# Attention scores with high and low parts stacked on the rows of a group, in place of masked fp32 copies

### What is the reference?

```python
q = rope((layernorm(x) @ Wq).reshape(b, n, 32, 8), pos)
k, v = split(ctx @ Wkv, 2)             # 32 heads of 8; k = rope(k, pos)
logits = einsum('bqhd,bkhd->bhqk', q, k) / sqrt(8)
w = softmax(logits)
attn = einsum('bhqk,bkhd->bqhd', w, v)
x = x + tanh(g) * (attn.reshape(b, n, 256) @ Wout + bout)
```

### Which lines change?

Queries and keys are split in a rounded high part and the low rest. A head's 8 elements are stored four times on the 32 rows of a group: keys as high, low, high, low, queries as high, high, low, low, so that one rounded (F32R) matmul sums all four products, one head at a time (256 columns). GpSimd splits the keys, lays them out through DRAM and rounds them. For the queries, ScalarE and VectorE split, TensorE spreads the rows by a 0/1 matrix, and ScalarE copies the result. The heads lie in another order on the groups. The projection's banks, the order of the first scores, and the semaphores of the second expert stage's weights change as well (five loads share one, two share another).

```diff
+            for un in range(2):  # in keys_pool, after rope
+                g.tensor_copy(k_hi[:, un, :].bitcast(F32R), kT[:, un, :])
+                g.tensor_tensor(k_lo[:, un, :], kT[:, un, :], k_hi[:, un, :], ALU.subtract)
+            for copy, part in enumerate([k_hi, k_lo, k_hi, k_lo]):
+                g.dma_start(keys_d[:, :, copy, :].rearrange("u p n -> p u n"), part[:, :, :])
+            g.dma_start(keys_in.rearrange("p (u s) n -> p u s n", u=2),
+                        keys_d.rearrange("u (s q) i n -> (q i) u s n", s=4))
+            for s in range(8):
+                g.tensor_copy(keys[:, s, :], keys_in[:, s, :])
...
+            def spread_out(th, un):
+                k = 2 * th + un
+                pe.wait_ge(T["q_lo"], k + 1)
+                for s in range(4):
+                    if s >= 2:
+                        pe.wait_ge(T["queries"], 4 * k + s - 1)
+                    for part, q in enumerate([q_hi, q_lo]):
+                        mm = nc.tensor.matmul(ps[:, query_bank(un, s % 2), :], group(spread, s)[:, part, :],
+                                              group(q, s)[:, un, th * 512:(th + 1) * 512], start=(part == 0), stop=(part == 1))
+                    mm.then_inc(T["E"], 1)
...
             def A(s, r):
-                nc.tensor.matmul(ps[:, ring_bank(n), :], group(qT, r)[:, un, q0:q0 + P],
-                                 group(km, r)[:, un, b, 2 * jp:2 * jp + 2, :].rearrange("p j k -> p (j k)"),
-                                 start=True, stop=True).then_inc(T["A"], 1)
+                for jj in range(2):
+                    heads = 4 * un + 2 * jp + jj
+                    mm = nc.tensor.matmul(ps[:, ring_bank(n), jj * SEQ:(jj + 1) * SEQ], group(queries, r)[:, heads, q0:q0 + P],
+                                          group(keys, r)[:, heads, b * SEQ:(b + 1) * SEQ], start=(jj == 0), stop=True,
+                                          skip_group_check=True)
+                mm.then_inc(T["A"], 1)
...
             def B(s, half, scores):
-                    nc.tensor.matmul(ps[:, score_bank(m), :], group(kT, r)[:, un, k0:k0 + P],
-                                     group(qm, r)[:, un, b, 2 * jp:2 * jp + 2, :].rearrange("p j q -> p (j q)"),
-                                     start=True, stop=False, skip_group_check=True)
+                    for jj in range(2):
+                        heads = 4 * un + 2 * jp + jj
+                        nc.tensor.matmul(ps[:, score_bank(m), jj * SEQ:(jj + 1) * SEQ], group(keys, r)[:, heads, k0:k0 + P],
+                                         group(queries, r)[:, heads, b * SEQ:(b + 1) * SEQ],
+                                         start=(jj == 0), stop=False, skip_group_check=True)
...
             project(0, 0)
             project(0, 1)
+            spread_out(0, 0)
+            first_scores(0)
             project(1, 0)
-            for s in range(4):
-                for r in range(4):
-                    A(s, r)
-                if s == 0:
-                    project(1, 1)
+            spread_out(0, 1)
+            first_scores(1)
+            spread_out(1, 0)
+            project(1, 1)
+            first_scores(2)
+            spread_out(1, 1)
+            first_scores(3)
...
         def att_act(act):
-                    for j in range(4):
-                        nc.scalar.activation(qm[:, un, 2 * th:2 * th + 2, j, :], src, ACT.Copy,
-                                             scale=marks[:, j:j + 1]).then_inc(T["qm"], 1)
+            def high(th, un):
+                nc.scalar.copy(q_hi[:, un, at], qT[:, un, at]).then_inc(T["q_hi"], 1)
+            def queries_in(th, un, sets):
+                for s in sets:
+                    act.wait_ge(T["E"], 4 * (2 * th + un) + s + 1)
+                    nc.scalar.copy(queries[:, 4 * un + s, th * 512:(th + 1) * 512], ps[:, query_bank(un, s % 2), :])
...
             def rope(th, un):
+                v.tensor_tensor(q_lo[:, un, at], qT[:, un, at], q_hi[:, un, at].bitcast(F32), ALU.subtract)
```

More of the change, by code:

```diff
@@ L30 @@
 SLOT_TILES = 2 * TOK // P + EXPERTS - 1
+Q_AT = 4096
+KEYS_AT = 2 * 32 * 256 // 2 + 2 * TOK
 TWO_PI = 2.0 * np.pi
@@ L64, in constants @@
             marks[p, 4 + p % 2] = 1.0
-    return {"marks": marks, "ident": ident, "rows": rows, "before": before, "freq": freq, "lower": lower, "numbers": numbers}
+    spread = np.zeros((P, 2, P), np.float32)
+    for k in range(P):
+        for copy in range(4):
+            spread[k, copy // 2, 4 * (k % 32) + copy] = 1.0
+    return {"spread": spread, "marks": marks, "ident": ident, "rows": rows, "before": before, "freq": freq, "lower": lower, "numbers": numbers}
 def program(nc, a, out):
@@ L112, in program @@
             w2_in = [one_by_one.enter_context(nc.sbuf_tensor(f"w2_in{e}", [P, 2, 2 * F1], F32)) for e in range(EXPERTS)]
+        with (nc.sbuf_tensor("in_front_of_q", [P, Q_AT], F32), nc.sbuf_tensor("q_lo", [P, 2, TOK], F32R) as q_lo,
+              nc.sbuf_tensor("in_front_of_keys", [P, KEYS_AT - Q_AT - 4 * TOK], F32),
+              nc.sbuf_tensor("q_hi", [P, 2, TOK], F32R) as q_hi,
+              nc.sbuf_tensor("keys", [P, 8, TOK], F32R) as keys,
+              nc.sbuf_tensor("v9_place", [P, NT * HEADS * (HD + 1)], F32),
+              nc.sbuf_tensor("queries", [P, 8, TOK], F32R) as queries):
+            pass
         arena = sb("arena", [P, ARENA])
@@ L190, in ln_pool, with ln_pe @@
             nc.gpsimd.tensor_tensor(rstd[:, :], vareps[:, :], minushalf[:, :], ALU.pow).then_inc(L["rstd"], 1)
-        def ln_pe(pe, n):
+        def ln_pe(pe, n, first_bank=0):
             for th in range(2):
@@ L197, in ln_pe, with ln_act @@
                     for q in range(4):
-                        mm = nc.tensor.transpose(ps[:, 2 * th + c, q * P:(q + 1) * P],
+                        mm = nc.tensor.transpose(ps[:, first_bank + 2 * th + c, q * P:(q + 1) * P],
                                                  xn[:, 4 * th + q, c * P:(c + 1) * P], ident[:, :])
                     mm.then_inc(L["xnT_ps"], 1)
-        def ln_act(act, n):
+        def ln_act(act, n, first_bank=0):
             for th in range(2):
@@ L205, in ln_act @@
                     act.wait_ge(L["xnT_ps"], 4 * (n - 1) + 2 * th + c + 1)
-                    nc.scalar.copy(xnT[:, c, th * 512:(th + 1) * 512], ps[:, 2 * th + c, :]).then_inc(L["xnT"], 1)
+                    nc.scalar.copy(xnT[:, c, th * 512:(th + 1) * 512], ps[:, first_bank + 2 * th + c, :]).then_inc(L["xnT"], 1)
         sbs = Region()
@@ L705, in moe0_sp @@
                 load_down(e, e)
+            sp.dma_start(spread_in, a["spread"]).then_inc(T["marks"], 16)
             with sp.Fori(0, EXPERTS // 2 - 1) as i:
@@ L810, in moe0_dve @@
             dve.wait_ge(M["acc"], 8 + 8 * EXPERTS)
-        r1 = Region(4096)
+        r1 = Region(Q_AT)
         qT = r1("qT", [P, 2, TOK])
@@ L823, in program @@
         kT = r1("kT", [P, 2, TOK])
-        km = r1("km", [P, 2, BATCH, 4, SEQ])
+        assert r1.used == KEYS_AT
+        keys_in = r1("keys_in", [P, 8, TOK])
+        spread_in = keys_in[:, 0, 0:2 * P].rearrange("p (a b) -> p a b", a=2)
         v9 = r1("v9", [P, NT, HEADS, HD + 1])
         raw = r1("raw", [P, 2, 2, TOK])
-        r1 = Region(r1.used - 4 * TOK)
-        qm = r1("qm", [P, 2, BATCH, 4, SEQ])
+        k_hi = r1("k_hi", [P, 2, TOK])
+        k_lo = r1("k_lo", [P, 2, TOK])
         mx = r1("mx", [P, 2, 16, 2])
@@ L838, in program @@
         marks = sb("marks", [P, 6])
+        spread = sb("spread", [P, 2, P], F32R)
+        keys_d = nc.dram_tensor("keys_d", [2, P, 4, TOK], F32, kind="Internal").ap()
         bout = pair_gt[0:1, 0:4, :].rearrange("p t e -> p (t e)")
@@ L844, in program @@
         AHEAD = 5
-        T = {n: sem("att_" + n) for n in ["ang", "red", "sin", "w", "sw", "proj", "rope", "marks", "km", "qm", "v9",
+        T = {n: sem("att_" + n) for n in ["ang", "red", "sin", "w", "sw", "proj", "rope", "marks", "km", "q_hi", "q_lo", "E", "queries", "kd", "v9",
                     "A", "ring", "split", "mp", "B", "exp", "pv", "o", "recip", "aT_ps", "aT",
@@ L942, in keys_pool @@
             g = nc.gpsimd
-            pool.wait_ge(T["marks"], 16)
+            pool.wait_ge(T["marks"], 32)
             pool.wait_ge(M["dn"], 3)
@@ L948, in keys_pool @@
                 g.tensor_copy(pick[:, s, :], marks[:, 4 + s:5 + s].to_broadcast([P, P])).then_inc(T["kp"], 1)
+            g.tensor_copy(spread.rearrange("p a b -> p (a b)"), spread_in.rearrange("p a b -> p (a b)")).then_inc(T["kp"], 1)
             g.memset(v9[:, :, :, HD:HD + 1].rearrange("p t h d -> p (t h) d"), 1.0).then_inc(T["v9"], 1)
@@ L955, in keys_pool @@
                 g.tensor_tensor(rb, rb, sin[:, :], ALU.mult).then_inc(T["kp"], 1)
-                pool.wait_ge(T["kp"], 3 + 3 * un + 2)
+                pool.wait_ge(T["kp"], 4 + 5 * un + 2)
                 g.tensor_tensor(kT[:, un, :], ra, rb, ALU.add).then_inc(T["kp"], 1)
-            for un in range(2):
-                pool.wait_ge(T["kp"], 3 + 3 * un + 3)
```

(111 more changed lines are left out.)

### What did one profiled run look like?

The page is one execution under the profiler, slowest core; times in us unless marked ns, Lnnn a source line. Parts: engine busy times, 40 slices in busy tenths (PEclk is TensorE's granted clock), DMA queues, the critical chain, the costliest instruction groups (busy, mean ns, idle before and its releaser), DMA issues.

```text
span 758.8 us, 11550 instructions
## 1 busy us (share of the span) xinstructions
PE 636.4 (84%) x3928; PEld 427.4 (56%) x3929; DVE 499.0 (66%) x889; ACT 320.1 (42%) x490; POOL 172.5 (23%) x115
## 2 busy tenths in 40 slices
PE   6557766689989999949799999999725999999983
PEld 4122222237778888844333333334425999999972
DVE  4999999975876556645657777731465775444435
ACT  3634444458323334305145555554122664444430
POOL 0637567630293000000000000000002233323210
PEclk9768999988999999988769999999856999999995
DMA  5000000002011111010000000001853655555505
GB/s 145 0 0 0 0 0 0 1 20 90 3 42 41 41 41 55 1 52 5 0 1 2 1 1 2 2 1 39 282 189 98 222 190 189 204 207 207 193 29 166
DMA packets 33993, 52.42 MB, mean 69 GB/s; under 512 B 4710, under 2 KB 26464, under 8 KB 33952
## 3 DMA queue, kind: packets, MB, share of 16 engines
q1 hardware_dynamic: 30088, 45.85, 18.4%
q0 software_dynamic: 2208, 6.03, 2.2%
q10 hardware_dynamic: 1664, 0.11, 0.2%
HBM read 46.87 MB, written 5.11 MB: 69 GB/s over the span
## 4 chain that ended last, share of the span: by engine, by line
PE 68%; DVE 17%; POOL 5%; issue 5%; ACT 2%; DMA 1%; DVEq 0%; POOLq 0%; SPq 0%; ACTq 0%
PE ps L1573 11%; PE ps L1044 10%; PE ps L724 10%; PE ps L1585 9%; PE ps L736 7%; POOL arena_high L454 5%; PE ps L1065 5%; DVE arena_high L329 4%; PE ps L1051 2%; PE ps L1007 2%; PE ps L1077 1%; PE ps L400 1%; PE ps L1021 1%; DVE h_r L685 1%; PE ps L1132 1%
## 5 line engine op out<-in xcount | busy, mean ns | idle before, releaser
L1197 DVE TENSOR_REDUCE arena<-ps 128x2 f32<-128x512 f32 x128 | 82.1, 686 | 38.0 <-PE ps L1021 38.0
L1158 ACT ACTIVATE arena_high<-ps 128x512 f32<-128x512 f32 x128 | 69.5, 594 | 71.7 <-PE ps L1051 69.9
L724 PE MATMUL ps<-xr,gu_r 128*128 128x512 f32 x384 | 92.1, 396 | 1.0 <-DVE gu_r L650 0.7
L400 PE MATMUL ps<-arena_high,ident 128*128 128x512 f32 x128 | 67.7, 654 | 30.0 <-POOL arena_high L454 30.0
L1573 PE MATMUL ps<-arena_high,w_in 128*128 128x128 f32 x736 | 88.0, 279 | 0.9 <-ACT arena_high L1642 0.9
L1044 PE MATMUL ps<-arena 32*128 32x512 f32 x256 | 86.3, 669 | 1.6 <-ACT arena_high L1158 1.1
L1573 PEld LDWEIGHTS ps<-arena_high,w_in 128*128 128x128 f32 x736 | 86.1, 195 | 1.6 <-ACT arena_high L1642 1.6
L454 POOL TENSOR_TENSOR arena_high<-arena_high,arena 128x1024 f32<-128x1024 f32 x32 | 74.5, 2348 | 42.7 <-PE ps L400 18.5
L724 PEld LDWEIGHTS ps<-xr,gu_r 128*128 128x128 f32 x384 | 72.2, 191 | 16.1 <-DVE gu_r L650 0.8
L1021 PE MATMUL ps<-arena 32*128 32x512 f32 x256 | 78.7, 700 | 2.6 <-DVE arena L1197 2.2
L190 POOL TENSOR_TENSOR rstd<-vareps,minushalf 128x8 f32<-128x8 f32 x4 | 7.0, 1762 | 318.9 <-DVE vareps L180 318.9
(11 more groups left out here) (272 smaller groups left out, 1065.4 us busy)
## 6 DMA issues: line engine op xcount, KB each, us to landing
w_in<-in_L_ffn_w SPq DMA_DIRECT2D x31, 1024.0 KB, 5.0
arena<-in_L_ffn_Wg SPq DMA_DIRECT2D x8, 256.0 KB, 3.1
arena<-in_L_ffn_Wu SPq DMA_DIRECT2D x8, 256.0 KB, 3.7
arena<-in_L_ffn_Wd SPq DMA_DIRECT2D x8, 256.0 KB, 2.8
X<-in_x SPq DMA_DIRECT2D x1, 1024.0 KB, 9.4
xn_d<-xn SPq DMA_DIRECT2D x1, 1024.0 KB, 5.5
xn<-y_d SPq DMA_DIRECT2D x2, 512.0 KB, 4.4
xnT<-y_d SPq DMA_DIRECT2D x2, 512.0 KB, 6.3
```

The source lines that it names most:

```text
L400: mm = nc.tensor.matmul(ps[:, 4 + 2 * e + th, :], ident[:, :], hC[:, e, th * 512:(th + 1) * 512], start=False, stop=False, skip_group_chec ...
L724: mm = nc.tensor.matmul(ps[:, 2 * f + g, :], gu_r[:, slot, wp, g, c, f * P:(f + 1) * P], xr[:, xp, c, th * 512:(th + 1) * 512], start=(c = ...
L1158: nc.scalar.activation(probs[:, o % 2, kc, k // 2, k % 2, :, :].rearrange("p j q -> p (j q)"), ps[:, score_bank(m), :], ACT.Exp, scale=flo ...
L1197: v.tensor_reduce(out, ps[:, ring_bank(n), :].rearrange("p (j k) -> p j k", j=2), AX.X, ALU.max, negate=True).then_inc(T["ring"], 1)
```

### How fast was the old version?

| | us |
|---|---|
| median of 3 runs | 766.34 (755.49 to 767.07) |
| profiled execution, its span | 760.59, 758.8 |
| TensorE busy | 636.4 (84%) |
| VectorE busy | 499.0 (66%) |
| ScalarE busy | 320.1 (42%) |
| GpSimd busy | 172.5 (23%) |

### Faster or slower?

The edit saved 3.6% of the run time.

The changed kernel takes 731.92 us (median of four runs, 730.42 to 735.32), against 760.91 us before (755.45 to 767.07): ratio 0.964, interval 0.957 to 0.971. The profiled spans are 729.8 and 758.8 us, 29.0 us apart.

| stage | before | after | difference |
|---|---|---|---|
| to the first expert stage's first matmul | 187.0 | 186.4 | -0.6 |
| first expert stage, to the scaling of its normed result | 153.8 | 149.6 | -4.2 |
| start of the attention, to the first step | 35.4 | 46.5 | +11.1 |
| loop of 32 steps and the last outputs | 148.9 | 111.3 | -37.5 |
| from there to the second expert stage's first matmul | 54.1 | 56.5 | +2.4 |

What follows compares the result with a forecast made beforehand. TensorE was taken to pace the attention loop: 0.7 us times 32 steps saves 23 us, a longer start costs 8, net 15 us off and a little more for scatter: 749 us, 8 in 10 between 735 and 766.

Steps and rivals of the forecast that it cites:

- The score half of a step: Attention loop, four fp32 score matmuls of 512 columns, twice a step: from 0.97 to 0.50 us, saving about 0.9 us.
- TensorE's own step: Attention loop: TensorE's time for one of 32 steps, 4.27 us before, left at 3.35 us by the shorter scores.
- VectorE's share: Attention loop: VectorE, busy 15.51 of 20 us, needs 3.3 us of each step, unchanged by the edit.
- The allowance for two near engines: Attention loop: TensorE and VectorE so near, with a four-bank ring between them, make the step 3.55 us.
- The start: Before the loop: copies, rounding, subtraction and spreading precede each quarter's scores, about 4 us each, half hidden; adds 8 us.
- The feared other side: Attention loop: 256-column weight loads take as long as their matmuls, step near 4.1 us; with longer start 770 us.

### Why was the prediction right in direction and too small?

The main cause of the gain is the rounded matmul type in place of fp32 in both kinds of scores (queries by keys for the maxima, keys by queries for the exponentials) at once. With both read as fp32 again and all else of the change kept, four steps went back from 12.99 to 17.20 us, the loop of 32 steps from 111.3 to 144.5 us, and the kernel took 766.8 us instead of 731.9.

1. **Direction and mechanism: right.** The forecast was that TensorE's fp32 scores pace the loop, that rounding them shortens it, and that a longer start takes some back: 15 us net and a little for scatter, 749 us, reckoned from the 766.34 us on record then (all four runs of before have a median of 760.91). All three happened, but 29.0 us came off between the profiled spans, and 731.92 us lies under the range of 735 to 766 us.

2. **The score half of a step: mis-sized, the first step that failed.** The forecast let it fall from 0.97 to 0.50 us, since as many weight loads remain with less matmul time to hide them. It fell to 0.35 us. Loads and matmuls of the four row groups overlap: the loads of two groups start 0.01 to 0.02 us apart in the trace, and the half takes 0.35 us with four groups at work and 0.34 with the two of the exponentials alone (479.98 to 480.32). TensorE's own step came to 3.06 us, as the steps without maxima show, and not 3.35 us. The Trainium skill says in "TensorEngine Tiling (Array Packing)", section "Tiling Modes", that different tiles can load weights and multiply in parallel; this trace agrees. Side by side also means that the group with the slower matmul sets the pace. It fits that before the change a step took 4.27 us both with the maxima's scores and without them (the half 0.97 us in both), and that rounding only the exponentials' scores gave 0.21 of the 1.05 us a step where the maxima's stayed fp32.

3. **VectorE's share: mis-sized, the second.** The forecast took 15.51 busy us of 20 for a fixed need of 3.3 us a step and, with TensorE's 3.35 us so near, put the step at 3.55. But the 20 us held more than their share of the work that ends a unit, and busy time per step isn't fixed. Over exactly four steps VectorE was busy 12.90 us before (412.05 to 429.20; 3.23 a step) and is busy 12.36 us after (398.73 to 411.75; 3.09): two reductions on their own take 1.29 us, four that had queued as little as 2.47 (0.62 each). The allowance for two near engines was about right on average and wrong in kind: the step came to 3.25 us because one step in four takes 3.86, while the others keep to TensorE's 3.05. With the reductions over half of the keys, the average fell from 3.25 to 3.07 us; so VectorE costs 0.2 us there. And the last five steps, which compute no maxima, fell to 3.06 us, where the forecast had 3.55 for all 32. In all, 37.5 us came off the loop where 23 were forecast: 27 steps by 1.04 us (17.15 less 12.99, by four) and five by 1.21 make 34 of them; the rest lies in the loop's first 16 us, at granted clock 0.50 in both kernels, and at its end, and was not taken apart.

4. **The start: right mechanism, a little short.** Forecast was 8 us more; it is 11.1 us (35.4 to 46.5). In each quarter of the queries rounding by ScalarE, subtraction by VectorE, spreading by TensorE and copies by ScalarE wait for one another. The granted clock falls there, too: from 360 to 365 us TensorE is busy 2.46 us, and from 365 to 370 us the clock is 0.50 (the 1.2 GHz level). The same eight records of a projection take 3.70 us at 355 and 5.81 us at 366. The kernel before with rounded operands and no split keeps a short start, 33.7 us.

5. **Not forecast.** The first expert stage became 4.2 us shorter. In the kernel before, VectorE's subtractions of 1,024 columns take 3.45, 3.39 and 2.14 us while GpSimd prepares the keys, and 1.2 us otherwise; with GpSimd's new order of work they take 1.22, 2.05 and 1.28 us there, and one of 2.06 us stands beside the later rounding of the keys. The Trainium skill says in "SBUF — State Buffer", section "SBUF: two separate sides", that a VectorE operation with two inputs from SBUF (the on-chip memory) and a GpSimd operation that reads SBUF need a shared port pair, which the one that starts first holds for its whole length. The long subtractions agree with that: the one at 206.71 us starts just after a GpSimd multiplication (206.67 to 209.07) and ends 1.09 us after it. It was not isolated, but two profiles with the old preparation show 153.8 us for this stage and six with the new one 149.3 to 151.5 us. On the other side, the stretch from the attention's last outputs to the second expert stage grew by 2.4 us, with router matmuls at granted clock 0.50 that take 7.00 us instead of 4.75.

6. **The feared other side,** weight loads that keep the step at 4.1 us, did not come: with as many loads left, the step is 3.25 us.

### What carries over to other kernels?

Where matmuls run side by side in row groups, price a step by its slowest group: making one kind cheaper gives little until the other is as cheap (0.21 of 1.05 us here), and a kind that runs beside one no faster is already free (4.27 us a step with and without the maxima's scores). A stretch of the trace in which one partner is missing (here the last steps) shows each engine's own floor; read it before adding up busy times. An engine's busy time can shrink a little when its instructions queue back to back (here from 12.90 to 12.36 us in four steps), so a busy share measured under waiting overstates its floor; and it should be read over whole periods of the loop.

### What did the runs show of the hardware that was not expected?

TensorE can stay at its lower clock while its records show no idle time. With the maxima's scores rounded and the exponentials' scores in fp32, the granted clock was 0.50 through a loop of 246 us, with TensorE busy 20.00 of 20 us in the stretches read (400 to 420 and 590 to 610), in two profiles; all four executions of the timed run lay between 864 and 869 us, some 100 us over the same kernel with both in fp32 (766.8 us). With the kinds exchanged the clock was back at 1.00 some 17 us into the loop, and with both in fp32 after 3.5 us; with both rounded on masked copies it took 48 us in the profiled execution. What in the mix holds it down was not found. A change of a matmul's type should therefore be read with the granted clock beside it: the same steps, rounded, took 4.9 us at 0.50 and 3.24 us at 1.00.
